# Decoder layer, head attention: VectorE norms the key heads of halves 3 to 15, behind the maxima, in place of ScalarE

## The chip, the cores and the metric

The kernel runs on the 8 cores of one Trainium2 chip. Every core works on 2 of the 16 batches (128 tokens of 256 features each) and needs nothing from the others. The metric is the device time of the slowest core in microseconds. Before the change it is 262.77 us, the median of 3 runs (262.49 to 263.22).

## The reference, cut to what matters

One layer of a decoder with a layernorm behind each of three parts: grouped attention with small heads, then an attention with a second input `ctx` ("head attention" below), then a mixture of experts. The change is in the second part:

```
ln_out = LN(x) ; q, k, v, qx = fp8-rounded ln_out @ weights        # 16 query heads, 8 key heads of 128
kx, vx = ctx @ w_kv_x
q, k, qx, kx = LN over each head of 128, times a weight, plus a bias
core = softmax(q k^T / sqrt(128)) v       xout = softmax(qx kx^T / sqrt(128)) vx
out  = fp8-rounded [core, xout] @ wproj.T
```

The norm of a key head is (k - mean) times 1/sqrt(variance + eps), over the 128 numbers of the head, for each token. This is the step that changes engines; its result is the same.

## The kernel before, in words

The program has three stages, A (small-head attention), B (head attention) and C (experts), and each engine has one list of instructions, written out by hand and executed in order. Engines meet only by semaphores; a wait stops all that stands behind it on its engine.

Stage B works in 16 halves, numbered h = 0 to 15. A half is one pair of key heads with their four query heads for one batch; even halves are `core`, odd halves `xout`. One half goes through these steps, all with 128 tokens on the partitions:

- TensorE projects the queries into a PSUM bank (`bank_q`, 4 heads of 128) and keys and values into another (`bank_kv`: 2 key heads, then 2 value heads). Two banks of each kind alternate.
- VectorE takes statistics (`query_stats`, L1102; `key_stats`, L1109; `aggregates`, L1116), GpSimd makes 1/sqrt from them (`roots`, L969 to L972).
- ScalarE norms the four query heads (`norm_q`, L1023) and the two key heads (`norm_k`, L1031), each in an instruction of its own that reads PSUM and writes `normed`, and copies the values out (`keep_v`, L1036).
- TensorE turns queries and keys (`turn_q`, L1258; `turn_k`, L1266); ScalarE brings them back with weight and bias (`keep_q`, L1041; `keep_k`, L1047); TensorE multiplies them (`scores`, L1276).
- VectorE takes the negated maxima of the scores (`maxima`, L1129), ScalarE the four exponentials with their sums (`exps`, L1054), VectorE the reciprocals (`sums`, L1134), GpSimd scales (`weights`, L979), TensorE turns (`turn_p`, L1285), ScalarE copies (`keep_p`, L1061), TensorE weighs the values (`weigh`, L1292), VectorE multiplies by a smoothing factor (`scaled`, L1139).
- Once in two halves VectorE rounds the outcome to fp8 (`rounding_begins`, L758 to L760; `rounding_adds`, L1151; `rounding_ends`, L1154), TensorE multiplies by the output weights (`out_product`, L1307), and VectorE adds that to the residual (`add_out`, L1159).

From half 2 to half 13 a loop runs on every engine (`steady`), with H counting up; in step H the engines finish half H and prepare later ones. Its orders are:

```
ScalarE: norm_q(H+1), keep_p(H-1), norm_k(H+1), keep_v(H+1), exps(H), keep_q(H+1), keep_k(H+1) [, split_high]
VectorE, even H: maxima(H), scaled(H-1), rounding_adds, sums(H), query_stats(H+3), rounding_ends, key_moments(H+3)
VectorE, odd H:  maxima(H), add_out, scaled(H-1), sums(H), rounding_begins, query_stats(H+3), key_moments(H+3)
TensorE: scores(H) [, out_product], weigh(H-1), turn_q(H+1), turn_k(H+1), project_q(H+3), project_kv(H+3), turn_p(H)
GpSimd:  weights(H) [, loads, split_low], roots(H+3)
```

Behind the loop each engine has its last steps written out, with `norm_k(15)` among ScalarE's. `split_high` is one more copy of ScalarE in the steps 2, 5 and 6 (and once before the loop). `exps(H)` waits for `maxima(H)`, `sums(H)` for `exps(H)`, `turn_k(h)` for `norm_k(h)`, and `project_kv(h)` writes into a bank only when `norm_k` and `keep_v` of the half before in that bank are done.

Of the kernel before, what the change touches and what calls it, by code (L numbers as in the profile page):

```python
# [12 lines left out]
ALU = mybir.AluOpType  # L13
# [729 lines left out]
XG, XH, XD = 8, 2, 128  # L743
PAIRS = XG // 2
PH = 2 * XH
# [153 lines left out]
def stage_b(nc, a, sem, sb, banks, xres, ident, e, a_done):  # L899
# [3 lines left out]
    HALVES = 2 * UNITS  # L903
    HEADS = PH + 2
# [25 lines left out]
    cat_ready, y_ready, y_used = sem("cat_ready"), sem("by_ready"), sem("by_used")  # L930
    b_dve = sem("b_dve")

    pair = lambda h: h // (2 * NB)
    batch = lambda h: h // 2 % NB

# [82 lines left out]
    def scalar(act):  # L1018
        def norm_q(h):
            s = h % 2  # L1020
            act.wait_ge(rstd_ready, 1 if h == 0 else h + 2)
            for i in range(PH):
                ins = act.activation(normed[:, s, i, :], bank_q[s][:, i * XD:(i + 1) * XD], ACT.Identity,  # L1023
                                     bias=nbias[:, s, i:i + 1], scale=nrstd[:, s, i:i + 1])
            ins.then_inc(q_normed, 1)

        def norm_k(h):
            s = h % 2
            act.wait_ge(rstd_ready, h + 2)
            for i in range(2):  # L1030
                ins = act.activation(normed[:, s, PH + i, :], bank_kv[s][:, i * XD:(i + 1) * XD], ACT.Identity,  # L1031
                                     bias=nbias[:, s, PH + i:PH + i + 1], scale=nrstd[:, s, PH + i:PH + i + 1])
            ins.then_inc(k_normed, 1)

        def keep_v(h):
            act.activation(vv[h % 3][:].rearrange("p g d -> p (g d)"), bank_kv[h % 2][:, 2 * XD:4 * XD], ACT.Copy).then_inc(v_kept, 1)  # L1036

        def keep_q(h):
            s = h % 2
            act.wait_ge(turned, 2 * h + 1)  # L1040
            act.activation(qT[:].rearrange("p h t -> p (h t)"), T_QP[:], ACT.Identity,  # L1041
                           bias=e.norm_b[:, s:s + 1], scale=e.norm_w[:, s:s + 1]).then_inc(q_kept, 1)

        def keep_k(h):
            s = h % 2
            act.wait_ge(turned, 2 * h + 2)
            act.activation(kT[:].rearrange("p h t -> p (h t)"), T_KO[:, 0:2 * P], ACT.Identity,  # L1047
                           bias=e.norm_b[:, 3 - s:4 - s], scale=e.norm_w[:, 3 - s:4 - s]).then_inc(k_kept, 1)

        def exps(h, heads=range(PH)):  # L1050
            s = h % 2
            act.wait_ge(max_ready, h + 1)
            for i in heads:
                ins = act.activation(probs[:, s, i, :], bank_s[s][:, i * P:(i + 1) * P], ACT.Exp,  # L1054
                                     bias=negmax[:, s, i:i + 1], accum_out=psum_[:, s, i:i + 1])
            if heads[-1] == PH - 1:
                ins.then_inc(exp_done, 1)

        def keep_p(h):
            act.wait_ge(pT_ready, h + 1)  # L1060
            act.activation(pT[:, h % 2].rearrange("p h t -> p (h t)"), T_QP[:], ACT.Copy).then_inc(pT_kept, 1)  # L1061

        def steady(at_end):
            split_high(act, *highs_at[1])
            for H in range(2, HALVES - 2):
                norm_q(H + 1)
                keep_p(H - 1)
                norm_k(H + 1)
                keep_v(H + 1)
                exps(H)  # L1070
                keep_q(H + 1)
                keep_k(H + 1)
                if H in highs_at:
                    split_high(act, *highs_at[H])

            norm_q(HALVES - 1)
            keep_p(HALVES - 3)
            norm_k(HALVES - 1)
            keep_v(HALVES - 1)
            exps(HALVES - 2, range(XH))  # L1080
            keep_q(HALVES - 1)
            keep_k(HALVES - 1)
            exps(HALVES - 2, range(XH, PH))
            exps(HALVES - 1)
            keep_p(HALVES - 2)
            keep_p(HALVES - 1)
            at_end(act)

        h = Stage()
        h.norm_q, h.norm_k, h.keep_v, h.keep_q, h.keep_k, h.keep_p, h.exps = norm_q, norm_k, keep_v, keep_q, keep_k, keep_p, exps  # L1090
        h.steady = steady
        return h
# [30 lines left out]
    def vector(dve):  # L1123
        link = Chain(dve, b_dve).link

        def maxima(h):
            s = h % 2
            dve.wait_ge(s_ready, h + 1)
            dve.tensor_reduce(negmax[:, s], bank_s[s][:].rearrange("p (h k) -> p h k", h=PH), AX_X, ALU.max,  # L1129
                              negate=True).then_inc(max_ready, 1)  # L1130

        def sums(h):
            dve.wait_ge(exp_done, h + 1)
            dve.reciprocal(precip[:, h % 2], psum_[:, h % 2]).then_inc(recip_ready, 1)  # L1134

        def scaled(h):
            s, gp = h % 2, pair(h)
            dve.wait_ge(o_ready, h + 1)
            dve.tensor_tensor(yb[h // 2 % 2][:, s], bank_s[s][:].rearrange("p (h t) -> p h t", h=PH),  # L1139
                              ap_bcast(e.smooth_r[:, s, gp * PH:(gp + 1) * PH], 2, P), ALU.mult).then_inc(o_used, 1)  # L1140

        def flat(t, s):

            return (t[:] if s is None else t[:, s:s + 1]).rearrange("p s h t -> p (s h t)")

        def rounding_begins(U, s=None):
            dve.wait_ge(o_used, 2 * U + (1 if s == 0 else 2))
            fp8_magic(dve, link, flat(yb[U % 2], s), flat(magic, s))

        def rounding_adds(U, s=None):  # L1150
            link(dve.tensor_tensor(flat(total, s), flat(yb[U % 2], s), flat(magic, s), ALU.add))  # L1151

        def rounding_ends(U, s=None):
            dve.tensor_tensor(flat(catq, s), flat(total, s), flat(magic, s), ALU.subtract).then_inc(cat_ready, 1)  # L1154

        def add_out(U):
            dve.wait_ge(y_ready, U + 1)
            x = xres[:, U % NB, :]
            dve.scalar_tensor_tensor(out=x, in0=T_KO[:, 0:D], scalar=e.out_scale[:, 0:1],  # L1159
                                     in1=x, op0=ALU.mult, op1=ALU.add).then_inc(y_used, 1)  # L1160

        def steady(at_end):
            for H in range(2, HALVES - 2):
                rounds, adds = (H - 3) // 2, (H - 5) // 2
                maxima(H)
                if H % 2 == 1 and adds >= 0:
                    add_out(adds)
                scaled(H - 1)
                if H % 2 == 0 and rounds >= 0:
                    rounding_adds(rounds)  # L1170
                sums(H)
                if H % 2 == 1 and rounds >= 0:
                    rounding_begins(rounds)
                if H + 3 < HALVES:
                    query_stats(dve, H + 3)
                if H % 2 == 0 and rounds >= 0:
                    rounding_ends(rounds)
                if H + 3 < HALVES:
                    key_moments(dve, H + 3)

            maxima(HALVES - 2)
            scaled(HALVES - 3)
            rounding_adds(UNITS - 3)
            rounding_ends(UNITS - 3)
            maxima(HALVES - 1)
            sums(HALVES - 2)
            rounding_begins(UNITS - 2)
            sums(HALVES - 1)
            add_out(UNITS - 3)
            rounding_adds(UNITS - 2)  # L1190
            rounding_ends(UNITS - 2)
            scaled(HALVES - 2)
            rounding_begins(UNITS - 1, 0)
            add_out(UNITS - 2)
            at_end(dve, 0)
            rounding_adds(UNITS - 1, 0)
            rounding_ends(UNITS - 1, 0)
            scaled(HALVES - 1)
            rounding_begins(UNITS - 1, 1)
            at_end(dve, 1)  # L1200
            rounding_adds(UNITS - 1, 1)
            rounding_ends(UNITS - 1, 1)
            at_end(dve, 2)
            add_out(UNITS - 1)

        def first_query_stats():
            query_stats(dve, 0).then_inc(st_done, 1)

        def first_key_stats():
            key_stats(dve, 0).then_inc(st_done, 1)  # L1210

        h = Stage()
        h.first_query_stats, h.first_key_stats, h.aggregates = first_query_stats, first_key_stats, lambda heads, n: aggregates(dve, 0, heads, n)
        h.query_stats, h.key_moments = lambda h: query_stats(dve, h), lambda h: key_moments(dve, h)
        h.maxima, h.sums, h.scaled, h.steady = maxima, sums, scaled, steady
        return h
# [132 lines left out]
    s = Stage()  # L1349
# [503 lines left out]
```

## Time and profile before

| what | value |
|---|---|
| time, median of 3 runs | 262.77 us (262.49 to 263.22) |
| time of the profiled execution | 263.07 us |
| span of its slowest core (core 1) | 261.2 us |
| granted TensorE clock, cores | 0.986 to 0.997 |
| busy, TensorE matmuls | 237.2 us (91%) |
| busy, VectorE | 184.7 us (71%) |
| busy, ScalarE | 177.5 us (68%) |
| busy, GpSimd | 165.2 us (63%) |

All rows of the trace are those of core 1, in us from the start of its span; 1.9 us of the profiled execution's time lie around the span. Stage B's loop runs from 71 to 140 us, stage C from about 152 us on. The shares of busy time in the table are means over three stages with different limits, so the loop has to be read by itself. A timeline row has a start, a duration, engine, line, operation, what is written and read, and in square brackets how long the engine sat idle before it and what released it. Instructions of one engine overlap a little: the next one may be shown as starting before the end of the one before it.

### The profile page before, as it was taken

What the parts mean: (1) busy time and instruction counts of PE and PEld (TensorE: products, weight loads), DVE (VectorE), ACT (ScalarE), POOL (GpSimd) and SP (SyncE); (2) the same over time, 40 slices, a digit from 0 to 9 for tenths busy, and PEclk for the clock granted to TensorE, in tenths of its full rate; (3) what the DMA queues carried; (4) which work ended last, traced back from release to release, by engine and by line L of the source; (5) the groups of instructions that cost most, each with busy time, mean ns of one, the idle gap of its engine ahead of it and who ended that gap; (6) DMA issues with size and microseconds to landing.
All of it is one profiled execution on the core that took longest, in us unless ns stands there. A gap on an engine that the chain in (4) does not pass through costs nothing.

```text
span 261.2 us, 5152 instructions; the slowest of 8 cores (259.3 to 261.2 us)
## 1 busy us (share of the span) xinstructions
PE 237.2 (91%) x1680; PEld 206.9 (79%) x1680; DVE 184.7 (71%) x554; ACT 177.5 (68%) x480; POOL 165.2 (63%) x207
## 2 busy tenths in 40 slices
PE   2879999999899999999996798999999989999991
PEld 0446559799678888798974588999999989999991
DVE  0589558976658898989887784787777765555554
ACT  1149755498999999999999335566775666666620
POOL 4089113675587868855572416969887768888802
PEclk9999999999999999999999899999999999999996
DMA  4744910869715254240013001656676457540001
GB/s 112 179 127 136 205 67 3 247 161 244 241 29 214 74 179 156 87 82 4 0 13 68 3 0 60 178 169 191 191 182 184 130 150 197 177 136 4 0 3 40
DMA packets 11324, 30.16 MB, mean 115 GB/s; under 512 B 2593, under 2 KB 4514, under 8 KB 10658
## 3 DMA queue, kind: packets, MB, share of 16 engines
q1 hardware_dynamic: 9280, 19.53, 26.3%
q0 software_dynamic: 1440, 10.03, 14.2%
q10 hardware_dynamic: 578, 0.27, 0.5%
q8 instruction: 14, 0.23, 0.4%
q14 instruction: 12, 0.10, 0.2%
HBM read 31.66 MB, written 0.26 MB: 122 GB/s over the span
## 4 chain that ended last, share of the span: by engine, by line
PE 46%; ACT 24%; DVE 13%; POOL 7%; issue 4%; POOLq 0%; DVEq 0%; ACTq 0%
ACT sb_b_probs L1054 7%; PE bank L1704 6%; PE bank L1706 6%; PE bank L1705 6%; ACT sb_normed L1023 5%; PE bank L1299 4%; PE bank L1728 3%; PE bank L1730 3%; PE bank L1729 3%; ACT sb_normed L1031 3%; ACT sb_qTb L1041 2%; POOL sb_e_wl L1441 2%; ACT sb_b_pT L1061 2%; ACT sb_kTb L1047 2%; DVE sb_b_st L1102 2%
## 5 line engine op out<-in xcount | busy, mean ns | idle before, releaser
L1441 POOL TENSOR_TENSOR sb_e_wl<-sb_e_raw,sb_e_wh 128x768 fp32r<-128x768 f32 x40 | 74.2, 1863 | 18.2 <-ACT sb_e_wh L1461 15.1
L1704 PE MATMUL bank<-sb_x_h,sb_e_wh 128*128 128x256 f32 x160 | 45.0, 281 | 0.3 <-POOL sb_e_wl L1441 0.3
L1706 PE MATMUL bank<-sb_x_l,sb_e_wh 128*128 128x256 f32 x160 | 44.6, 279 | 0.0
L1705 PE MATMUL bank<-sb_x_h,sb_e_wl 128*128 128x256 f32 x160 | 44.6, 279 | 0.0
L1501 ACT ACTIVATE sb_e_hid_h<-bank 128x256 fp32r<-128x256 f32 x40 | 15.5, 386 | 31.1 <-DVE bank L1630 23.3
L1461 ACT ACTIVATE sb_e_wh<-sb_e_raw 128x768 fp32r<-128x768 f32 x40 | 33.4, 845 | 0.0
L1704 PEld LDWEIGHTS bank<-sb_x_h,sb_e_wh 128*128 128x128 f32 x160 | 30.1, 188 | 0.5 <-issue 0.5
L1705 PEld LDWEIGHTS bank<-sb_x_h,sb_e_wl 128*128 128x128 f32 x160 | 30.0, 188 | 0.0
L1706 PEld LDWEIGHTS bank<-sb_x_l,sb_e_wh 128*128 128x128 f32 x160 | 30.0, 188 | 0.0
L979 POOL TENSOR_TENSOR sb_b_probs<-sb_b_probs,sb_b_precip 128x256 f32<-128x256 f32 x32 | 21.4, 687 | 12.3 <-DVE sb_b_precip L1134 11.6
L1023 ACT ACTIVATE sb_normed<-bank,sb_b_nbias,sb_b_nrstd 128x128 f32<-128x128 f32 x64 | 25.4, 541 | 1.7 <-POOL sb_b_nbias L972 1.7
L1054 ACT ACTIVATE sb_b_probs<-bank,sb_b_negmax 128x128 f32<-128x128 f32 x64 | 23.5, 417 | 4.0 <-DVE sb_b_negmax L1129 4.0
L1564 DVE TENSOR_TENSOR sb_e_hid_l<-bank,sb_e_hid_h 128x256 fp32r<-128x256 f32 x40 | 17.0, 424 | 11.5 <-ACT sb_e_hid_h L1501 11.3
L1728 PE MATMUL bank<-sb_e_wh,sb_e_hid_h 128*128 128x256 f32 x80 | 23.0, 287 | 0.8 <-DVE sb_e_hid_l L1564 0.8
L971 POOL TENSOR_TENSOR sb_b_nrstd<-sb_b_nvar,sb_b_minus_half 128x6 f32<-128x6 f32 (+2 forms) x17 | 22.2, 1308 | 1.4
L1230 PE MATMUL bank<-sb_w,sb_xq_h 128*128 128x512 f32 (+1 forms) x64 | 22.1, 362 | 0.8 <-issue 0.8
L1730 PE MATMUL bank<-sb_e_wh,sb_e_hid_l 128*128 128x256 f32 x80 | 22.7, 283 | 0.0
L1729 PE MATMUL bank<-sb_e_wl,sb_e_hid_h 128*128 128x256 f32 x80 | 22.6, 282 | 0.0
L1231 PE MATMUL bank<-sb_w,sb_xq_l 128*128 128x512 f32 (+1 forms) x64 | 20.3, 338 | 0.0
L1292 PE MATMUL bank<-sb_b_pT,sb_vv 128*128 128x256 f32 x64 | 18.3, 411 | 1.9 <-ACT sb_b_pT L1061 1.9
L1276 PE MATMUL bank<-sb_kTb,sb_qTb 128*128 128x128 f32 x128 | 17.0, 276 | 1.1 <-ACT sb_kTb L1047 1.1
L1488 ACT ACTIVATE sb_e_sg<-bank 128x256 f32<-128x256 f32 x40 | 15.3, 383 | 3.9 <-PE bank L1706 3.9
(205 smaller groups left out, 641.2 us busy)
## 6 DMA issues: line engine op xcount, KB each, us to landing
sb_e_raw<-w_tiles SPq DMA_DIRECT2D x40, 384.0 KB, 3.6
sb_w<-w_pairs POOLq DMA_DIRECT2D x4, 1536.0 KB, 9.3
sb_wc_raw<-wc_pairs SPq DMA_DIRECT2D x4, 512.0 KB, 6.5
sb_wp<-wproj_pairs POOLq DMA_DIRECT2D x4, 512.0 KB, 9.0
sb_sel<-sel POOLq DMA_DIRECT2D x1, 1536.0 KB, 8.0
sb_xT<-xT SPq DMA_DIRECT2D x1, 256.0 KB, 4.1
sb_w_o<-w_oT SPq DMA_DIRECT2D x1, 256.0 KB, 3.3
sb_xres<-x SPq DMA_DIRECT2D x1, 256.0 KB, 7.2
```

The costliest lines, as they stand in the source:

```text
L971: link(pool.tensor_tensor(nrstd[:, s, part], nvar[:, s, part], e.minus_half[:, part], ALU.pow))
L1023: ins = act.activation(normed[:, s, i, :], bank_q[s][:, i * XD:(i + 1) * XD], ACT.Identity, bias=nbias[:, s, i:i + 1], scale=nrstd[:, s, i ...
L1054: ins = act.activation(probs[:, s, i, :], bank_s[s][:, i * P:(i + 1) * P], ACT.Exp, bias=negmax[:, s, i:i + 1], accum_out=psum_[:, s, i:i ...
L1230: pe.matmul(out, e.x_h[:, b, kind, c, :], w8[gp % 2][:, c, cols], start=(c == 0), stop=False)
L1441: pool.tensor_tensor(w_l[k][:], e.raw[t % RAWS][:], w_h[k][:].bitcast(F32), ALU.subtract).then_inc(w_ready, 1)
L1461: act.activation(w_h[k][:], e.raw[t % RAWS][:], ACT.Copy).then_inc(w_high, 1)
L1704: pe.matmul(bank[:, 0:NT], w_h[k][:, col], e.x_h[:, c, :], start=(c == 0), stop=False)
L1705: pe.matmul(bank[:, 0:NT], w_l[k][:, col], e.x_h[:, c, :], start=False, stop=False)
L1706: mm = pe.matmul(bank[:, 0:NT], w_h[k][:, col], e.x_l[:, c, :], start=False, stop=(c == KC - 1))
L1728: pe.matmul(out, hid_h[p][:, own(b)], wd_h, start=(t <= NCH), stop=False)
L1729: pe.matmul(out, hid_h[p][:, own(b)], wd_l, start=False, stop=False)
L1730: mm = pe.matmul(out, hid_l[p][:, own(b)], wd_h, start=False, stop=(chunk(t) or t == TILES - 1))
```

## The change

The two instructions of `norm_k` go from ScalarE to VectorE for the halves 3 to 15 (13 halves; 0, 1 and 2 stay with ScalarE). VectorE computes the same by subtracting the mean and multiplying by the root, reading both as per-partition scalars, and does it in step H right behind `maxima(H)`, for half H+1. `keep_v(H+1)` on ScalarE reads the same PSUM bank and now waits until the two instructions of VectorE are done; it stands in front of `exps(H)` as before.

```diff
+    SHARED_FROM = 3
@@ def scalar(act)
         def keep_v(h):
+            if h >= SHARED_FROM:
+                act.wait_ge(k_normed, h + 1)
             act.activation(vv[h % 3][:].rearrange("p g d -> p (g d)"), bank_kv[h % 2][:, 2 * XD:4 * XD], ACT.Copy).then_inc(v_kept, 1)
@@ steady
             for H in range(2, HALVES - 2):
                 norm_q(H + 1)
                 keep_p(H - 1)
-                norm_k(H + 1)
                 keep_v(H + 1)
                 exps(H)
...
             norm_q(HALVES - 1)
             keep_p(HALVES - 3)
-            norm_k(HALVES - 1)
             keep_v(HALVES - 1)
             exps(HALVES - 2, range(XH))
@@ def vector(dve)
+        def norm_k(h):
+            s = h % 2
+            dve.wait_ge(rstd_ready, h + 2)
+            for i in range(PH, HEADS):
+                ins = dve.tensor_scalar(normed[:, s, i, :], bank_kv[s][:, (i - PH) * XD:(i - PH + 1) * XD], mv[:, s, i, 0:1],
+                                        nrstd[:, s, i:i + 1], ALU.subtract, ALU.mult)
+            ins.then_inc(k_normed, 1)
@@ steady
             for H in range(2, HALVES - 2):
                 rounds, adds = (H - 3) // 2, (H - 5) // 2
                 maxima(H)
+                norm_k(H + 1)
...
             maxima(HALVES - 2)
+            norm_k(HALVES - 1)
             scaled(HALVES - 3)
```

## Rows read from the trace of the kernel before

**Rows 1.** The page's first part: busy time of each engine, share, instructions.

```profile
PE 237.2 (91%) x1680; PEld 206.9 (79%) x1680; DVE 184.7 (71%) x554; ACT 177.5 (68%) x480; POOL 165.2 (63%) x207
```

**Rows 2.** Busy time in two stretches of the loop, maxima to maxima.

```profile
118.31:129.73 11.42, 11.35 (x75) 9.69 (x74) 10.20 (x38) 10.91 (x37) 6.72 (x12) 1.00 0.01 2
129.73:140.58 10.85, 9.31 (x61) 7.44 (x60) 8.49 (x26) 10.34 (x36) 7.29 (x13) 1.00 0.28 48
```

**Rows 3.** The chain of waits through steps 10 and 11: start, length, what.

```profile
119.00 1.51 ACT sb_b_probs L1054 x8
120.51 0.67 ACT sb_qTb L1041
...
123.53 0.70 ACT sb_normed L1031 x2
124.51 1.41 ACT sb_b_probs L1054 x8
126.13 0.33 DVE sb_b_y L758
```

**Rows 4.** Timeline of ScalarE: first exponential of half 10, keep_v(12), first of half 11.

```profile
119.00 0.37 ACT L1054 ACTIVATE sb_b_probs<-bank,sb_b_negmax 128x128 f32<-128x128 f32 x1 [0.51 <-DVE sb_b_negmax L1129]
...
124.05 0.46 ACT L1036 ACTIVATE sb_vv<-bank 128x256 f32<-128x256 f32 x1
124.31 0.46 ACT L1054 ACTIVATE sb_b_probs<-bank,sb_b_negmax 128x128 f32<-128x128 f32 x1
```

**Rows 5.** Timeline of VectorE in steps 10 and 11.

```profile
118.31 0.66 DVE L1129 TENSOR_REDUCE sb_b_negmax<-bank 128x4 f32<-128x512 f32 x1
118.88 0.68 DVE L1139 TENSOR_TENSOR sb_b_y<-bank,sb_smooth_r 128x512 bf16<-128x512 f32 x1
...
120.61 0.18 DVE L1134 RECIPROCAL sb_b_precip<-sb_b_psum 128x4 f32<-128x4 f32 x1 [0.45 <-ACT sb_b_probs L1054]
120.71 0.86 DVE L1102 BATCH_NORM_STATS2 sb_b_st<-bank 128x6 f32<-128x128 f32 x4
...
123.48 0.69 DVE L1129 TENSOR_REDUCE sb_b_negmax<-bank 128x4 f32<-128x512 f32 x1
...
125.22 0.69 DVE L1139 TENSOR_TENSOR sb_b_y<-bank,sb_smooth_r 128x512 bf16<-128x512 f32 x1 [0.38 <-PE bank L1292]
125.95 0.18 DVE L1134 RECIPROCAL sb_b_precip<-sb_b_psum 128x4 f32<-128x4 f32 x1
```

**Rows 6.** Groups of VectorE over the span, shapes apart: count, busy us, mean ns.

```profile
L1564 DVE TENSOR_TENSOR sb_e_hid_l<-bank,sb_e_hid_h 128x256 fp32r<-128x256 f32 x40 | 17.0, 424 | 11.5 <-ACT sb_e_hid_h L1501 11.3
L1102 DVE BATCH_NORM_STATS2 sb_b_st<-bank 128x6 f32<-128x128 f32 x64 | 14.1, 284 | 3.1 <-PE bank L1231 2.9
L1572 DVE SCALAR_TENSOR_TENSOR sb_xres<-bank,sb_chunk_w,sb_xres 128x256 f32<-128x256 f32 x32 | 13.9, 477 | 0.1
...
L374 DVE TENSOR_SCALAR sb_xres<-bank,sb_ln_mv,sb_ln_rstd 128x256 f32<-128x256 f32 x2 | 1.1, 544 | 0.8 <-POOL sb_ln_rstd L367 0.8
```

**Rows 7.** Timeline of TensorE: turn_k(11) and scores(11).

```profile
118.97 0.38 PE L1266 MATMUL bank<-sb_ident,sb_normed 128*128 128x128 f32 x2
...
122.39 1.06 PE L1276 MATMUL bank<-sb_kTb,sb_qTb 128*128 128x128 f32 x8
```

**Rows 8.** Timelines of the halves off the pattern: maxima(2), sums(3), maxima(7), sums(7), maxima(14), exps(14).

```profile
71.17 0.69 DVE L1129 TENSOR_REDUCE sb_b_negmax<-bank 128x4 f32<-128x512 f32 x1 [0.29 <-PE bank L1276]
...
79.73 0.18 DVE L1134 RECIPROCAL sb_b_precip<-sb_b_psum 128x4 f32<-128x4 f32 x1 [0.50 <-ACT sb_b_probs L1054]
...
100.18 0.69 DVE L1129 TENSOR_REDUCE sb_b_negmax<-bank 128x4 f32<-128x512 f32 x1
...
103.10 0.18 DVE L1134 RECIPROCAL sb_b_precip<-sb_b_psum 128x4 f32<-128x4 f32 x1 [0.48 <-ACT sb_b_probs L1054]
...
140.58 0.69 DVE L1129 TENSOR_REDUCE sb_b_negmax<-bank 128x4 f32<-128x512 f32 x1 [1.21 <-PE bank L1276]
...
141.31 0.37 ACT L1054 ACTIVATE sb_b_probs<-bank,sb_b_negmax 128x128 f32<-128x128 f32 x1
```

## The prediction

> **What bounds the kernel now.** The first view is the busy time of the engines: TensorE 91%, VectorE 71%, ScalarE 68% [rows 1]. It says little, since it averages three stages, and the change touches only stage B's loop. So the second view is the busy time in two stretches of that loop. In 118.31 to 129.73 us, one pair of steps (10 and 11, 11.42 us), TensorE shows 11.35 us busy, ScalarE 10.91, VectorE 10.20 [rows 2]. All three look full, so shares can't tell who leads, and one has to follow who waits for whom.
>
> That is the third view, the chain of waits [rows 3]. From the exponentials of half 10 at 119.00 it stays on ScalarE, through the query and key copies, the query norm and the key norm (0.70 us for two instructions), to the end of the exponentials of half 11; there it changes to VectorE (L758 at 126.13) and comes back to ScalarE with the next maxima. So the bound is a ring over two engines: in the step from an even to an odd half ScalarE leads, in the one from an odd to an even half VectorE does. The timelines show how close the other one is. Where VectorE leads, ScalarE idles 0.51 us before the exponentials for the maxima [rows 4]. Where ScalarE leads, the maxima of half 11 start at 123.48 and take 0.69, so they end at 124.17, and the exponentials start at 124.31 [rows 4, 5]: VectorE has 0.14 us to spare. The reciprocals (sums) then wait for the exponentials, 0.45 us in the even half [rows 5]. This nearness decides the case.
>
> **What the change does to the ring.** I cut each step at two points of VectorE: M(H), the start of the maxima, and R(H), the start of the reciprocals behind the exponentials.
>
> From M to R before: in even halves 118.31 to 120.61, 2.30 us; in odd ones 123.48 to 125.95, 2.47 us [rows 5]. The even form stands in five steps (4, 6, 8, 10, 12), the odd form in four (5, 9, 11, 13), each within 0.02 us.
>
> From M to R after. Four terms:
> 1. Start of the maxima to the start of the next instruction of VectorE: 118.31 to 118.88, 0.57 us [rows 5].
> 2. The two norm instructions. The trace of this loop has no such operation. The nearest is the final layernorm, the same operation with the same two per-partition scalars from PSUM, but twice as wide: 0.544 us [rows 6]. Width: a two-tensor operation from PSUM with no such scalar takes 0.424 for 256 columns and one with one scalar 0.477 [rows 6], so a scalar costs about 0.06, and two explain 0.544. Statistics of 128 columns from PSUM, without scalars, take 0.284 [rows 6]. So 0.284 + 0.12 = 0.41 us each. Back to back they overlap: four statistics take 0.86 instead of 4 x 0.284 [rows 5], 0.09 each time. Two norms: 0.41 + 0.41 - 0.09 = 0.73 us. Lower bound: both like statistics, 0.48. Upper bound: no overlap at all, behind the maxima's full 0.66 to 0.69 as well, so 0.69 + 0.82 = 1.51 from M in place of 0.57 + 0.73 = 1.30; lower, 0.57 + 0.48 = 1.05.
> 3. ScalarE's wait sees this 0.03 us later (as 118.97 to 119.00 [rows 4, 5]), then keep_v runs, and the exponentials start 0.26 behind it (124.05 to 124.31 [rows 4]). Upper bound, if they had to wait for its end: 0.46.
> 4. Start of the exponentials to the reciprocals: 119.00 to 120.61, 1.61 us [rows 4, 5].
> Sum: 1.30 + 0.03 + 0.26 + 1.61 = 3.20 us. VectorE itself is ready sooner: scaled ends 2.43 behind M in the odd half (123.48 to 125.91 [rows 5]), and in the even half it has only two operations of 0.6 us behind the norms, so the exponentials set R.
>
> The Trainium skill ("VectorE: DVE Perf Modes", the section on the TRN2 errata) prices a PSUM source at 120 cycles plus one per element at 0.96 GHz. For 128 elements that is an estimate of 0.26 us an instruction, 0.52 for two, 1.21 from M without overlap; the sum below would be about 1.2 us smaller. The 0.544 us of the layernorm [rows 6] is more than that page's price for 256 elements (0.39), so I keep to the row.
>
> From R to the next M nothing gets shorter. Odd to even, VectorE runs without a gap (the chain lies on it [rows 3]). Even to odd, 120.61 to 123.48 is 2.87 us, and scores(11) ends at 122.39 + 1.06 = 123.45 [rows 5, 7], so TensorE's path behind the reciprocals takes as long as VectorE's. ScalarE's saved 0.70 us would shorten only its own leg, which no longer leads: from R(10) back by term 4 to the end of its exponentials, keep_v(12) stood ready at 124.05, 3.44 us behind R(10) [rows 4, 5], without the norm 2.74; the new wait ends 2.87 + 1.30 + 0.03 = 4.20 behind R(10). The gain there turns into 1.4 us of idle time of ScalarE; from an odd half to an even one, where M comes 3.78 behind R, into 2.3.
>
> The same wait on others: behind keep_v stand exps, keep_q, keep_k; that is what is summed here. turn_k(11) on TensorE, with the projections of step 10 behind it, was issued at 118.97, 0.66 behind M [rows 5, 7]; now it waits to 1.30, and is 0.64 later. The projections feed the statistics, due only behind R at 3.20, and turn_p, which waits for GpSimd's weights behind the same R, so this hides under the later exponentials. It would cost up to 0.6 a step if that cover went. The mean and root that VectorE reads are made two steps ahead. No DMA and no queue moves.
>
> The sum:
> - even steps 4, 6, 8, 10, 12: 5 x (3.20 - 2.30) = 4.50
> - odd steps 5, 9, 11, 13: 4 x (3.20 - 2.47) = 2.92
> - step 7, where ScalarE had a split to do and was later: 100.18 to 103.10, 2.92 [rows 8]: 0.28
> - steps 2 and 3 together, 71.17 to 79.73, 8.56 us [rows 8], become 3.20 + 2.87 + 3.20 = 9.27: 0.71
> - step 14: the exponentials started 0.73 behind M (140.58 to 141.31 [rows 8]), and will at 1.30 + 0.03 + 0.26 = 1.59: 0.86; scores(15) hang on them through the copies behind.
> Total 9.3 us. Stage C starts that much later and does the same work. The profiled execution took 263.07 us, its span 261.2 with 1.9 around it; it becomes 272.3. It lies 0.3 above the median of the runs shown, so I predict 272.0 us.
>
> **The rivals.**
> A, cheap norms: the mechanism as above, but two instructions cost 0.48 (1.05 from M). 13 x 0.25 = 3.2 less: 268.8. For: statistics read the same bank at that price. Against: the 0.544 row.
> B, dear copy: the exponentials start only behind keep_v's end, or the norms don't overlap: 13 x 0.20 = 2.6 more for either, 274.6, with both 277.
> C, the other side, faster: ScalarE's order is the bound alone, and the removed 0.70 comes back in all 13 halves: 9.1 us less, 253.7. For: ScalarE is busy 10.91 of 11.42 us and the chain lies mostly on it. It holds only if VectorE's maxima plus norms end before ScalarE comes to keep_v, so VectorE would have to be over 1.4 us earlier than in the rows. The Trainium skill ("ScalarE: Activation LUTs", Rules for kernel authors) advises VectorE over ScalarE for adds and multiplies, which speaks for this rival; here the two instructions go from 0.70 to about 0.73 us, which does not bear it out.
> D, no measurable change: VectorE becomes the bound but packs, its waits for the exponentials filled. Busy 10.20 plus 2 x 0.48 to 2 x 0.73 is 11.16 to 11.66 a pair against 11.42, over six pairs -1.6 to +1.4: about 262.8. Against: the wait stands in front of the exponentials, so they can't start while VectorE norms.
> E, TensorE's clock falls as it waits longer. 11.35 busy of some 13.0 would be 87%; the stretch 129.73 to 140.58 has 9.31 of 10.85, 86%, at a granted clock of 1.00 (2.4 GHz) [rows 2]. If it fell to 1.2 GHz, turn_p and scores, 1.5 us a half on the ring, would double, 19 us more: 291.
>
> **How the numbers follow.** Forecast 0.62, A 0.17, B 0.10, C 0.03, D 0.05, E 0.03. The range 268.2 to 275.3 takes in A and most of B. A measurement tells 0.3% (0.8 us) from no change: faster has C and a part of D, 0.04; same the rest of D, 0.04; slower 0.92.
>
> **What would show it.** VectorE has 26 new instructions of about 0.41 us, and L1031 is down to 6. M to R is 3.2 us in all steps from 3 on, and a pair of steps near 13.0 us. ScalarE idles before keep_v, about 1.4 us in odd steps and 2.3 in even ones, released by `normed` of VectorE, and no longer before the exponentials. R to M stays 2.87 and 3.78 (125.95 to 129.73 [rows 2, 5]). It is wrong if ScalarE shows no idle before keep_v, if R to M grows by turn_k's delay, or if stage C's length changes.

## The result and the profile after

The changed kernel takes 272.71 us (median of 4 runs, 272.33 to 273.42) against 262.63 us before (also 4 runs): 1.0385 times as long, 95% interval 1.0355 to 1.0414. The forecast was 272.0.

In part of the runs the cores of one die or both show a mean granted clock of 0.92 to 0.93 and need 8 to 9 us more, all of it in stage C (in `clamp_early` 100.2 us there on core 6, 91.3 on core 1), so where few runs were free of that I compare the median span of the cores whose clock stayed over 0.97: 260.2 us for the kernel before, 269.9 for the changed one.

The groups of VectorE and ScalarE, shapes apart, on core 1 of the changed kernel (busy us, mean ns): 26 norms on VectorE, and 6 left on ScalarE.

```profile
L1137 DVE TENSOR_SCALAR sb_normed<-bank,sb_b_mv,sb_b_nrstd 128x128 f32<-128x128 f32 x26 | 9.4, 402 | 0.0
...
L1032 ACT ACTIVATE sb_normed<-bank,sb_b_nbias,sb_b_nrstd 128x128 f32<-128x128 f32 x6 | 2.5, 478 | 0.7 <-POOL sb_b_nbias L973 0.7
```

The timeline of VectorE through steps 10 and 11 of the changed kernel, core 1, which answers to [rows 5]. Maxima are now L1130, the norms L1137, the reciprocals L1143.

```profile
123.59 0.66 DVE L1130 TENSOR_REDUCE sb_b_negmax<-bank 128x4 f32<-128x512 f32 x1
124.17 0.72 DVE L1137 TENSOR_SCALAR sb_normed<-bank,sb_b_mv,sb_b_nrstd 128x128 f32<-128x128 f32 x2
...
126.81 0.18 DVE L1143 RECIPROCAL sb_b_precip<-sb_b_psum 128x4 f32<-128x4 f32 x1 [0.73 <-ACT sb_b_probs L1057]
...
129.68 0.69 DVE L1130 TENSOR_REDUCE sb_b_negmax<-bank 128x4 f32<-128x512 f32 x1
...
132.86 0.18 DVE L1143 RECIPROCAL sb_b_precip<-sb_b_psum 128x4 f32<-128x4 f32 x1 [0.76 <-ACT sb_b_probs L1057]
...
136.65 0.66 DVE L1130 TENSOR_REDUCE sb_b_negmax<-bank 128x4 f32<-128x512 f32 x1
```

The pair of steps takes 136.65 - 123.59 = 13.06 us instead of 11.42. From maxima to reciprocals it is 3.22 us in the even step (2.30 before) and 3.18 in the odd one (2.47 before); from reciprocals to the next maxima 2.87 and 3.79, as before. So all of the growth lies between the maxima and the end of the exponentials. The same steps on ScalarE (keep_v is L1039, the exponentials L1057), which answers to [rows 4]:

```profile
124.92 0.39 ACT L1039 ACTIVATE sb_vv<-bank 128x256 f32<-128x256 f32 x1 [2.12 <-DVE sb_normed L1137]
125.20 0.36 ACT L1057 ACTIVATE sb_b_probs<-bank,sb_b_negmax 128x128 f32<-128x128 f32 x1
...
131.04 0.39 ACT L1039 ACTIVATE sb_vv<-bank 128x256 f32<-128x256 f32 x1 [1.31 <-DVE sb_normed L1137]
```

ScalarE now idles 2.12 and 1.31 us in front of the copy of the values, 3.43 us a pair, where it idled 0.51 in front of the exponentials. The norms that it was spared (0.70 us a step) are 1.4 us of that, 0.5 it idled before, and the rest is the loop's new length, 1.64 us a pair. The chain of waits shows the ring closing over both engines in each step:

```profile
123.67 0.57 DVE sb_b_negmax L1130
124.25 0.65 DVE sb_normed L1137 x2
124.90 0.02 issue
124.92 0.39 ACT sb_vv L1039
125.31 1.41 ACT sb_b_probs L1057 x8
...
126.81 0.18 DVE sb_b_precip L1143
126.99 0.78 DVE sb_b_st L1103 x4
127.77 1.03 DVE sb_b_catq L1163
```

Against [rows 3] ScalarE's leg (query copy, key copy, query norm) is gone from the chain; VectorE's work of the even step stands there instead.

### The profile page after: what moved, and what is told of

The parts are those of the page before. It is cut to its first block, busy times and chain, and to the rows that moved or that the text cites. A ratio compares the mean times of both kernels' runs of the same rounds, so it can differ in the third digit from the quotient of the medians.

```text
span 270.7 us, 5152 instructions; the slowest of 8 cores (269.7 to 270.7 us)
## 1 busy us (share of the span) xinstructions
PE 242.1 (89%) x1680; PEld 207.7 (77%) x1680; DVE 192.4 (71%) x580; ACT 169.3 (63%) x454; POOL 165.8 (61%) x207
## 4 chain that ended last, share of the span: by engine, by line
PE 48%; DVE 25%; ACT 10%; POOL 8%; issue 4%; POOLq 0%; DVEq 0%; ACTq 0%
ACT sb_b_probs L1057 6%; PE bank L1715 6%; PE bank L1717 6%; PE bank L1716 6%; PE bank L1310 4%; DVE sb_b_st L1103 3%; PE bank L1739 3%; DVE sb_b_negmax L1130 3%; DVE sb_normed L1137 3%; PE bank L1741 3%; PE bank L1740 3%; PE bank L1287 2%; DVE sb_b_catq L1163 2%; POOL sb_e_wl L1452 2%; DVE sb_b_mv L1117 2%
## 5 line engine op out<-in xcount | busy, mean ns | idle before, releaser
L1024 ACT ACTIVATE sb_normed<-bank,sb_b_nbias,sb_b_nrstd 128x128 f32<-128x128 f32 x64 | 24.7, 497 | 1.7 <-POOL sb_b_nbias L973 1.7
L1575 DVE TENSOR_TENSOR sb_e_hid_l<-bank,sb_e_hid_h 128x256 fp32r<-128x256 f32 x40 | 17.0, 424 | 11.7 <-ACT sb_e_hid_h L1512 11.5
L1057 ACT ACTIVATE sb_b_probs<-bank,sb_b_negmax 128x128 f32<-128x128 f32 x64 | 22.7, 372 | 2.0 <-DVE sb_b_negmax L1130 2.0
L972 POOL TENSOR_TENSOR sb_b_nrstd<-sb_b_nvar,sb_b_minus_half 128x6 f32<-128x6 f32 (+2 forms) x17 | 22.2, 1308 | 1.4
L1039 ACT ACTIVATE sb_vv<-bank 128x256 f32<-128x256 f32 x16 | 6.2, 386 | 20.0 <-DVE sb_normed L1137 20.0
```

Source lines behind the costliest of these rows:

```text
L972: link(pool.tensor_tensor(nrstd[:, s, part], nvar[:, s, part], e.minus_half[:, part], ALU.pow))
```

## The experiments

All changes are against the changed kernel or the kernel before, as said. "Pair" is the time from one even maxima to the next in the steps around 10, 11.42 us before.

**1. The copy behind the exponentials (copy_behind_exps).** Against the changed kernel, and the same behind the loop:

```diff
                 keep_p(H - 1)
-                keep_v(H + 1)
                 exps(H)
+                keep_v(H + 1)
```

> The changed kernel with keep_v(H+1) behind exps(H) instead of in front of it: VectorE still does the norms, but no exponential stands behind ScalarE's wait. My theory (the price is the wait in front of the exponentials): M to R falls from 3.2 us to about 2.5 in both kinds of steps (now bounded by VectorE's own norms, scaled and adds), which gives back some 0.7 us in 13 halves; project_kv waits for the later copy and may cost up to 0.5 us in the even steps. Expected 266 us, between 264.5 and 267.5. Rival (the work on VectorE itself is the price, wherever the wait stands): no better than 271 us.

Measured: 1.0038 times the kernel before, interval 1.0016 to 1.0059 (264.2 us, below the expected range). Of the 3.85% lost, 3.5 are back (8.4 of 9.7 us by spans), though VectorE does every norm as in the changed kernel. The timeline of VectorE:

```profile
106.98 0.66 DVE L1130 TENSOR_REDUCE sb_b_negmax<-bank 128x4 f32<-128x512 f32 x1
...
109.51 0.18 DVE L1143 RECIPROCAL sb_b_precip<-sb_b_psum 128x4 f32<-128x4 f32 x1
...
112.56 0.69 DVE L1130 TENSOR_REDUCE sb_b_negmax<-bank 128x4 f32<-128x512 f32 x1
...
114.91 0.17 DVE L1143 RECIPROCAL sb_b_precip<-sb_b_psum 128x4 f32<-128x4 f32 x1
...
118.68 0.66 DVE L1130 TENSOR_REDUCE sb_b_negmax<-bank 128x4 f32<-128x512 f32 x1
```

Maxima to reciprocals is 2.53 and 2.35 us with no idle before the reciprocals, as expected. The expectation of 266 us was too high: I priced the later project_kv at up to 0.5 us an even step, and the leg from the even reciprocals to the odd maxima grew only from 2.87 to 3.05, 0.18 us. The pair takes 11.70. The rival (VectorE's work is the price by itself) is out. The move also takes the copy's own 0.28 us out from in front of the exponentials; what the wait costs by itself is shown by experiments 3 and 4.

The 0.18 us are not the copy's alone. TensorE in the even step:

```profile
108.69 0.44 PE L1277 MATMUL bank<-sb_ident,sb_normed 128*128 128x128 f32 x2 [0.49 <-DVE sb_normed L1137]
...
111.80 1.06 PE L1287 MATMUL bank<-sb_kTb,sb_qTb 128*128 128x128 f32 x8
```

turn_k still waits for VectorE's norm and starts 1.35 us behind the maxima, where it was 0.66, and the projections and turn_p stand behind it. The scores end at 112.86, and the maxima start at 112.90. The late copy adds at most 0.1 to turn_k's 0.69: project_kv starts at 109.92, 0.25 behind the instruction in front of it, where the usual distance is 0.23, and its next one 0.31 behind. Of the two delays together 0.18 come through. So with the earlier reciprocals the cover that the prediction named for turn_k's delay is used up, as it had said could happen.

**2. ScalarE's relief alone (no_key_norm).** Against the kernel before; from half 3 on nobody norms the keys (left out of the computation, behind the loop too; project_kv's wait for `norm_k` is cut off at 3 in the same way):

```diff
-                norm_k(H + 1)
                 keep_v(H + 1)
...
-            pe.wait_ge(k_normed, h + 1)
+            pe.wait_ge(k_normed, min(h + 1, 3))
+            if h >= 3:
+                pe.wait_ge(v_kept, h + 1)
```

> The kernel before without any key norm for the halves 3 to 15 (left out of the computation; turn_k turns what an earlier half left, and waits for keep_v instead). This is ScalarE's relief of 2 x 0.35 us a half alone. My theory: the relief is worth little, as VectorE leads or is 0.14 us behind: about 262 us, 0.5 to 1.5 us under the kernel before. Rival (ScalarE's order bounds the loop): 0.70 us come back in each of 13 halves, 253.5 us.

Measured: 0.9957 times the kernel before, interval 0.9936 to 0.9979, that is 0.6 to 1.7 us less. ScalarE is spared 9.1 us and the program gets back 1.1. The waits between 90 and 140 us show where the rest went (in all, times, longest; first the kernel before, then this one):

```profile
ACT sb_b_probs L1054 <- DVE sb_b_negmax L1129: 1.5, 3, 0.5
ACT sb_b_probs L1054 <- DVE sb_b_negmax L1127: 6.1, 8, 1.4
```

Before, ScalarE waited for the maxima 1.5 us in this stretch; now it waits 6.1. The saved time has become idle time in front of the exponentials, since VectorE is late. That is about the most that the change could have won, had the norms cost VectorE nothing.

**3. VectorE's load alone (load_without_wait).** Against the kernel before:

```diff
+        def load(h):
+            dve.wait_ge(rstd_ready, h + 2)
+            for i in range(2):
+                ins = dve.tensor_scalar(spare[:, i, :], e.z[:, i, :], mv[:, h % 2, PH + i, 0:1],
+                                        nrstd[:, h % 2, PH + i:PH + i + 1], ALU.subtract, ALU.mult)
+            ins.then_inc(spare_done, 1)
...
                 maxima(H)
+                load(H + 1)
```

> The kernel before, with ScalarE's norm_k in place and two more operations of VectorE behind each maxima from step 2 to 14: the same operation with the same two per-partition scalars, from SBUF and 256 wide (0.41 us in the rows of before, as the norms of the changed kernel), into a spare tile; nobody waits for them. VectorE's load alone. My theory: they fill VectorE's waits for the exponentials (0.45 us in even steps) and for TensorE (odd steps), and cost about 0.2 us in five or six even steps: 264 us, between 263.3 and 265. Rival (the load is the price): 13 x 0.65 = 8.5 us, 271 us or more.

Measured: 1.0015 times the kernel before, interval 0.9994 to 1.0036. The two operations read SBUF and are twice as wide, but take as long as the norms (0.72 us for two), and are almost free:

```profile
119.91 0.66 DVE L1130 TENSOR_REDUCE sb_b_negmax<-bank 128x4 f32<-128x512 f32 x1
120.49 0.72 DVE L1136 TENSOR_SCALAR sb_b_spare<-sb_z,sb_b_mv,sb_b_nrstd 128x256 f32<-128x256 f32 x2
...
122.45 0.18 DVE L1142 RECIPROCAL sb_b_precip<-sb_b_psum 128x4 f32<-128x4 f32 x1
```

From maxima to reciprocals it is 2.54 us instead of 2.30, and the idle time of 0.45 before the reciprocals [rows 5] is gone: it was the cover.

**4. The load and the wait (load_with_wait).** Against experiment 3, one wait more on ScalarE, which keeps its own key norm:

```diff
         def keep_v(h):
+            if h >= 3:
+                act.wait_ge(spare_done, h - 2)
```

> The kernel load_without_wait, with keep_v(H+1) on ScalarE waiting for the two spare operations. ScalarE still does its own norm_k. So this has the wait of the changed kernel but not its relief of ScalarE. My theory: the relief was worth nothing, because ScalarE came to keep_v 1.3 us (odd steps) and 2.1 us (even steps) too early in the changed kernel; with norm_k back it still is 0.6 us early. So the time is that of the changed kernel, 272.5 us within 0.8. Rival (the relief paid part of the bill): slower by up to 9 us, 276 to 281 us.

Measured: 1.0373 times the kernel before, interval 1.0341 to 1.0404, against 1.0385 for the changed kernel. One wait turned 0.15% into 3.7%. The loop, from maxima(2) to maxima(14), takes 77.6 to 77.7 us on five of its eight cores, as on the four cores of the changed kernel whose granted clock stayed at 1.00 in it (69.7 in experiment 3). Since these two operations touch neither the bank nor `normed`, the bank that VectorE and ScalarE share has no visible part in the price. And ScalarE's key norm, here still in place, costs nothing: the timeline shows ScalarE idle in front of the copy even so.

```profile
124.38 0.38 ACT L1039 ACTIVATE sb_vv<-bank 128x256 f32<-128x256 f32 x1 [1.45 <-DVE sb_b_spare L1138]
130.50 0.38 ACT L1039 ACTIVATE sb_vv<-bank 128x256 f32<-128x256 f32 x1 [0.63 <-DVE sb_b_spare L1138]
```

1.45 and 0.63 are the 2.12 and 1.31 of the changed kernel less 0.7 each. So in the changed kernel the relief of ScalarE was pure idle time.

**5. The norms twice (norms_twice).** Against the changed kernel, each norm once more into a spare tile ahead of it:

```diff
         def norm_k(h):
...
+            for i in range(PH, HEADS):
+                dve.tensor_scalar(spare[:, i - PH, :], bank_kv[s][:, (i - PH) * XD:(i - PH + 1) * XD], mv[:, s, i, 0:1],
+                                  nrstd[:, s, i:i + 1], ALU.subtract, ALU.mult)
```

> The changed kernel with each norm of VectorE done twice, first into a spare tile and then into its own: four operations instead of two behind the maxima, ScalarE waiting for the last. My theory (what VectorE does between maxima and ScalarE's wait counts in full, 13 times): two more starts of 0.32 us in each of 13 halves, 8.3 us more than the changed kernel: 281 us, between 280 and 282. Rival (VectorE's waits of 0.73 us for the exponentials take some of it in): 276 us or less.

Measured on the cores of undisturbed clock: 278.3 us span (median of 25 core spans of 6 runs) against 269.9 of the changed kernel, 8.4 us more. Expected were 8.3. The timeline, core 0:

```profile
127.71 0.66 DVE L1131 TENSOR_REDUCE sb_b_negmax<-bank 128x4 f32<-128x512 f32 x1
128.29 0.72 DVE L1138 TENSOR_SCALAR sb_b_spare<-bank,sb_b_mv,sb_b_nrstd 128x128 f32<-128x128 f32 x2
128.92 0.72 DVE L1141 TENSOR_SCALAR sb_normed<-bank,sb_b_mv,sb_b_nrstd 128x128 f32<-128x128 f32 x2
131.57 0.18 DVE L1147 RECIPROCAL sb_b_precip<-sb_b_psum 128x4 f32<-128x4 f32 x1 [0.73 <-ACT sb_b_probs L1058]
```

Two more norms add 0.63 us of start to start, maxima to reciprocals goes from 3.22 to 3.86, and the wait before the reciprocals is still 0.73: nothing is absorbed. What VectorE does ahead of ScalarE's wait counts in full.

**6. Using the slack that the ring shows (clamp_early, and once more as clamp_early_again).** If VectorE leads from the odd to the even half and idles 0.45 us in the even step, work should move from the one to the other. Against the kernel before:

```diff
                 if H % 2 == 0 and rounds >= 0:
                     rounding_adds(rounds)
+                if H % 2 == 0:
+                    clamp((H - 2) // 2)      # the first operation of rounding_begins, L758, taken out there
                 sums(H)
```

> The kernel before with one thing moved: the clamp of rounding_begins (L758, 0.40 us) goes from the odd step, where VectorE leads, into the even step before it, between rounding_adds and sums, where VectorE waits 0.45 us for the exponentials. My theory of the ring: each odd-to-even leg gets 0.43 us shorter in five steps (ScalarE's idle of 0.51 us before the even exponentials falls to about 0.1), and the even step grows by no more than 0.1: 1.7 to 2.2 us less than before, 260.8 us. Rival (the loop is bound by ScalarE's or TensorE's whole load, so VectorE's order doesn't matter): no change, 262.7.

> clamp_early once more, beside the kernel before: by its rows a pair of steps takes 11.18 us instead of 11.42, 1.4 us less in all: 261.3 us. No change would be 262.7.

Measured: spans of 259.0 us (36 core spans) and 259.3 (24) against 260.3 and 260.2 for the kernel before beside them: 0.9 to 1.3 us less, half of what I expected first. It is small but clear: from maxima(2) to maxima(14) all eight cores of both profiled runs need 68.2 to 68.4 us, against 69.1 to 69.4 before. The timeline of core 1 shows the miss:

```profile
113.58 0.17 DVE L1135 RECIPROCAL sb_b_precip<-sb_b_psum 128x4 f32<-128x4 f32 x1
113.67 0.39 DVE L760 TENSOR_SCALAR sb_b_magic<-sb_b_y 128x1024 uint16<-128x1024 uint16 x1
114.10 0.72 DVE L761 TENSOR_SCALAR sb_b_magic<-sb_b_magic 128x1024 bf16<-128x1024 bf16 x1
...
116.85 0.69 DVE L1130 TENSOR_REDUCE sb_b_negmax<-bank 128x4 f32<-128x512 f32 x1 [0.17 <-PE bank L1284]
117.78 0.69 DVE L1140 TENSOR_TENSOR sb_b_y<-bank,sb_smooth_r 128x512 bf16<-128x512 f32 x1 [0.23 <-PE bank L1300]
...
119.56 0.18 DVE L1135 RECIPROCAL sb_b_precip<-sb_b_psum 128x4 f32<-128x4 f32 x1
```

The odd-to-even leg is shorter by 0.52 us (3.27 instead of 3.79), more than asked. But the even step took 2.71 us instead of 2.30: the maxima now come so early that scaled waits 0.23 us for TensorE, and the clamp no longer hides. With the odd step 0.12 shorter (2.35 instead of 2.47) the pair is 11.18, 0.24 less.

**7. The same in the changed kernel (clamp_early_changed, and again).**

> The same move in the changed kernel, where VectorE waits 0.73 us for the exponentials in even steps: fully hidden there, 0.43 us less in five or six odd steps: 2.2 us less than the changed kernel, 270.4 us. Rival: no change, 272.6.

> clamp_early_changed once more: the clamp hides in VectorE's wait of 0.73 us, which the changed kernel has in every even step, so here the whole 0.4 to 0.5 us a pair is gained: 2.2 to 2.8 us under the changed kernel (1.0385 of before), 270.2 us.

Measured: spans of 267.5 us (26) and 267.3 (20) against 269.9: 2.4 to 2.6 us less. Here the even step has 0.73 us of idle time and keeps 0.26 of it, so the clamp is covered; the even step grows by 0.03 only, and the gain of the next leg stays.

**8. The same in experiment 1 (clamp_early_copy_behind).**

> The same move in copy_behind_exps, whose VectorE no longer waits for the exponentials in any step. My theory: nothing can be hidden, what the odd step saves the even step pays: 263.7 us, within 0.7 of copy_behind_exps (1.004 of the kernel before). If it gained as in the two others (2 us, 261.7), there would be slack that the rows of copy_behind_exps don't show.

Measured: a span of 260.4 us (26) against 261.5 for copy_behind_exps: 1.1 us less, where no change was expected. This missed. The timeline of core 1 has 3.02 us from maxima to reciprocals in the even step (2.53 in experiment 1) and 3.27 from the odd reciprocals on (3.77), which cancel as expected; but the next leg, from the even reciprocals at 120.17 to the maxima at 123.04, is back at 2.87 from 3.05. With later reciprocals TensorE's delay (turn_k and the projections behind it, experiment 1) is covered again, as in the changed kernel.

**9. A version that beats both (adds_first_clamp_early, and again as adds_first_again).** Against clamp_early, rounding_adds goes in front of scaled in the even step, into the 0.23 us of experiment 6:

```diff
-                scaled(H - 1)
                 if H % 2 == 0 and rounds >= 0:
                     rounding_adds(rounds)
+                scaled(H - 1)
                 if H % 2 == 0:
                     clamp((H - 2) // 2)
```

> The kernel before with the clamp in the even step (as clamp_early) and, in the same step, rounding_adds in front of scaled instead of behind it. In clamp_early the even step grew from 2.30 to 2.71 us from maxima to reciprocals, 0.23 us of it a wait of scaled for TensorE's weigh; rounding_adds fills that wait. Theory: 2.4 us from maxima to reciprocals, so the pair of steps falls from 11.42 (before) and 11.18 (clamp_early) to about 10.95, close to ScalarE's 10.91 busy: 2.4 to 3 us under the kernel before, 260.0 us. Rival (TensorE's scores bound the odd-to-even leg, where VectorE already waited 0.17 us for them): no better than clamp_early, 261.3 us.

> adds_first_clamp_early once more, beside the kernel before. By its rows a pair of steps takes 10.99 us where the kernel before takes 11.42, with ScalarE busy for all of it; over the five pairs from step 4 to 13 that is 2.2 us: 260.6 us. If the order of VectorE didn't matter the time would be 262.7.

Measured: the undisturbed runs took 261.17 and 261.13 us, one in each set, against 262.91 for the kernel before beside the second; the spans are 258.4 (32 and 50 core spans) against 260.2 and 260.1. So it is 1.7 to 1.8 us (0.7%) faster than the kernel before and 11.5 us faster than the changed one. From maxima(2) to maxima(14) all eight cores of both profiled runs need 67.2 to 67.3 us, against 69.1 to 69.4. Expected were 2.4 to 3 us, and then 2.2; both were too much. Two stretches from maxima to maxima, with the columns of [rows 2] (length; busy time and count of TensorE's matmuls, its weight loads, VectorE, ScalarE, GpSimd; granted clock, DMA share, GB/s):

```profile
106.19:117.18 10.99, 10.99 (x75) 9.89 (x76) 10.01 (x37) 10.99 (x38) 7.83 (x14) 1.00 0.28 48
117.18:128.17 10.99, 10.99 (x75) 9.77 (x75) 10.02 (x37) 10.94 (x38) 6.71 (x13) 1.00 0.01 2
```

The pair is 10.99 us, and TensorE is busy for all of it. The chain of waits in this stretch runs over TensorE alone; from 110.16:

```profile
110.16 0.47 PE bank L1293 x4
110.63 0.89 PE bank L1284 x8
111.52 0.87 PE bank L1315 x8
112.39 0.87 PE bank L1300 x4
```

I had expected ScalarE's 10.9 us to be the next bound; both engines show 10.99 busy, and the chain names TensorE. The rival was right in part: the odd-to-even leg stays at 3.27 us, with the maxima waiting 0.17 for the scores, and only the even step got shorter (2.52 instead of 2.71). With the kernel's present matmuls, the order of VectorE has little more to give in these steps.

## Why the prediction was right, and which steps were off

- **The two norms.** 0.41 us each and 0.73 together were forecast from the twice as wide layernorm; measured are 0.40 and 0.72. The cheap end (0.48, rival A) is out, and so is no overlap at all (rival B). The Trainium skill's price for a PSUM source ("VectorE: DVE Perf Modes", the section on the TRN2 errata), an estimate of 0.26 us, is under the measured 0.40 of this form with two per-partition scalars; the row decides.
- **Maxima to the next instruction** 0.57 forecast, 0.58 and 0.60 measured; **wait and copy** 0.03 + 0.26 forecast, measured some 0.03 and 0.28; **exponentials to reciprocals** 1.61 and 1.61. The sum of 3.20 stands at 3.22 and 3.18.
- **Reciprocals to maxima** unchanged, 2.87 and 3.79. **Idle time of ScalarE** 1.4 and 2.3 forecast, 1.31 and 2.12 measured.
- **turn_k's delay.** On TensorE turn_k(11) is issued 1.35 us behind the maxima (0.66 before, 1.30 forecast) and waits 0.52 for the norm; no maxima is later for it. The cover held in the changed kernel, and was used up in experiment 1.
- **The loop.** From maxima(2) to maxima(14) the sum says 8.4 us more, the trace of core 1 8.29 (71.42 to 149.12 against 71.17 to 140.58).
- **Step 14 and the tail: the terms that were off.** The exponentials of half 14 come 1.64 us behind the maxima (forecast 1.59), but maxima(15) comes 5.01 behind maxima(14) instead of 3.93, 1.08 more and not 0.86. On core 4, at a granted clock of 1.00, it is 0.92; over all cores 0.91 to 1.27. From maxima(15) to stage C's first `hid_l` (L1564 before, L1575 after) the sum had nothing; the cores show from 1.02 us less to 0.93 more. Stage C, forecast as unchanged, takes 0.08 to 0.17 longer.
- **The total.** Core 1's span grew by 8.7 us, the median over the cores by 9.5 and the time by 10.1, against the 9.3 of the sum. The granted clock of TensorE explains most of the spread between cores (last section): it fell in the last step of the loop on four cores, where the loop grew by 8.4 to 9.4 us instead of the 8.2 to 8.5 of the other four. That the forecast of 272.0 came within 0.7 of 272.71 is partly luck, since these terms stood in no sum and differ in sign from core to core.
- **Rivals C and D.** C (ScalarE bounds alone) fell in experiment 2: 1.1 us for 9.1. The advice of the Trainium skill on which it could lean ("ScalarE: Activation LUTs", Rules for kernel authors) did not carry here, since ScalarE's time had no price and the instruction was no cheaper on VectorE. D (VectorE packs) is what experiment 1 shows when no exponential stands behind the wait, and experiment 3 when nobody waits: 1.004 and 1.0015. It was no mistake of size but of place: in the change as it is, the wait stands in front of them. The prediction had called that the reason against D, and experiment 4 showed it alone. E (TensorE's clock falls) happened on a small scale only, in the last step of the loop on cores 2, 3, 5 and 6; up to there the granted clock was 1.00 on every core.

keep_v waits for the norms because VectorE and ScalarE would otherwise read one PSUM bank at once; the changed kernel without this wait was not run. The Trainium skill ("PSUM — Partial Sum Buffer", PSUM bank collisions raise a hardware error) says that two engines must not touch the same bank in the same partitions at the same time, reads included; no run here shows it.

## What to carry to other kernels

Where two engines hand work to each other in a ring, price a moved instruction by where the receiving engine does it and by what stands behind the wait that comes with it: two operations of the same length cost 0.15% with nobody waiting, 0.4% with a copy waiting behind the exponentials, and 3.8% with that copy in front. Before relieving an engine because it looks full, take the work away altogether in one run; here that gave 1.1 us of 9.1 and would have ended the idea. And look for idle time of the leading engine in the neighbouring step: moving 0.4 us there, and putting one more operation into a wait, gave 1.7 to 1.8 us, more than the whole relief of ScalarE.

## What was not expected of the hardware

**Two engines slow each other.** L758, L759 and L760 do the same kind of operation on the same shape, but in the loop the first takes 0.40 us and the others 0.72. The kernel before, step 11, VectorE and GpSimd:

```profile
126.05 0.40 DVE L758 TENSOR_SCALAR sb_b_y<-sb_b_y 128x1024 bf16<-128x1024 bf16 x1
126.48 0.72 DVE L759 TENSOR_SCALAR sb_b_magic<-sb_b_y 128x1024 uint16<-128x1024 uint16 x1
...
126.21 1.46 POOL L979 TENSOR_TENSOR sb_b_probs<-sb_b_probs,sb_b_precip 128x256 f32<-128x256 f32 x2 [0.30 <-DVE sb_b_precip L1134]
```

The first starts before GpSimd's weights (two operations in 1.46 us in this step, 1.18 in the other), the others while they run; so it is in the changed kernel and in clamp_early. In clamp_early (rows above) the operation that had taken 0.72 as second takes 0.39 as first. That is why the odd-to-even leg gained 0.64 us in experiment 7 (117.99 to 121.13, 3.14 instead of 3.78) for a clamp of 0.43. No run takes GpSimd's operation away, so that GpSimd is the cause is read from these positions and not tested by itself. The Trainium skill ("SBUF — State Buffer", SBUF: two separate sides) says that VectorE in its two-port modes and GpSimd share a pair of ports, one blocking the other; the trace agrees as far as both get slower.

**TensorE's clock at the end of stage B.** A stretch of the kernel before (maxima(15) to the end of the stage), then two of the changed kernel (from maxima(14), from maxima(15)), core 1. Columns as in [rows 2]; the granted clock is the third number from the end.

```profile
144.51:150.50 5.99, 4.19 (x19) 2.94 (x18) 5.31 (x10) 2.11 (x9) 3.09 (x4) 0.79 0.01 3
```

```profile
149.12:154.13 5.01, 3.20 (x20) 2.47 (x21) 3.22 (x6) 2.92 (x11) 0.00 (x0) 0.95 0.00 0
154.13:159.50 5.37, 4.65 (x22) 2.87 (x21) 5.23 (x10) 2.16 (x10) 3.08 (x4) 0.73 0.01 3
```

Both have a stretch at the lower level (1.2 GHz): before at 148 to 151 us, behind waits of TensorE of 0.86, 0.25 and 0.69 us; in the changed kernel at 154 to 157 us, behind a wait of 1.81 us for the keys of half 15 (1.11 before). There scores(15) takes 1.34 us instead of 1.16, and the weighing of half 14, which the kernel before did at the lower level, runs at full speed:

```profile
148.00 2.07 PE L1292 MATMUL bank<-sb_b_pT,sb_vv 128*128 128x256 f32 x4 [0.69 <-ACT sb_b_pT L1061]
...
157.84 1.13 PE L1303 MATMUL bank<-sb_b_pT,sb_vv 128*128 128x256 f32 x4 [0.69 <-ACT sb_b_pT L1064]
```

The other cores of the same two executions show what that is worth. In the kernel before, this weighing takes 1.46 to 2.07 us on cores 0, 1 and 4, and the stretch from maxima(15) to stage C's first `hid_l` 23.1 to 23.2; on the other five it takes 1.13 and the stretch 22.2. In the changed kernel cores 0, 1, 4 and 7 have 1.13 and 22.2, cores 2, 3 and 6 have 1.45 to 2.07 and 23.1, and core 5 lies between with 22.8. So where the fall lands moves this stretch by up to 1 us either way. On cores 2, 3, 5 and 6 of the changed kernel the granted clock was at 0.50 to 0.51 already from 149 to 150.5 us, behind waits of 1.9 and 0.25 us for GpSimd's weights of half 13, and the loop ended up to 0.9 us later. In the kernel before, no core's clock fell in the loop, from 71 to 140 us.
